# Last layer of a fused attention and mixture kernel: scores and peaks issued alternately on TensorE's row halves, each with a wait of its own

## The edit

`scores(n)` and `peak(m)`, which issued two products each after one wait for the later bank, become `score(n)` and `peak(m, r)`, which issue one product after a wait for its own bank. A new function issues four of them: score n (row half 0), peak (m, 1) (row half 1), peak (m, 0) (row half 0), score n + 1 (row half 1). Where m is 0, at a window's start, score n + 1 stands right behind score n, as before. The two peaks of a pair change places, in `k_order`, on TensorE and in VectorE's reductions; so a pair's first peak now waits for the reduction three places back, that is the second of the pair before the previous one, and its second peak for the first of the previous pair, where the pair before waited as a whole for the latter.

```diff
 def k_order(on):
-        out += [(2 * a, 0), (2 * a, 1)] if "next" in on else []
+        out += [(2 * a, 1), (2 * a, 0)] if "next" in on else []
...
-                def scores(n):
+                def score(n):
                     qc, kb, h = UNITS[n]
-                    wait(pe, s_used, win.s_done(n + 1) - S_BANKS)
-                    for r in range(2):
-                        rows = slice(64 * r, 64 * r + 64)
-                        pe.matmul(seat(n + r)[:, :], kT[rows, win.slot("own"), h // 2, kb * P:(kb + 1) * P],
-                                  qT[rows, win.slot("own"), h // 2, qc * HALF:(qc + 1) * HALF],
-                                  start=True, stop=True).then_inc(s_made, 1)
+                    rows = slice(64 * (h % 2), 64 * (h % 2) + 64)
+                    pe.matmul(seat(n)[:, :], kT[rows, win.slot("own"), h // 2, kb * P:(kb + 1) * P],
+                              qT[rows, win.slot("own"), h // 2, qc * HALF:(qc + 1) * HALF],
+                              start=True, stop=True).then_inc(s_made, 1)
...
-                def peak(m):
+                def peak(m, r):
                     j, g, half = PEAKS[m]
+                    slot = win.slot("next")
+                    rows = slice(64 * r, 64 * r + 64)
+                    pe.matmul(free_bank((m, r))[:, :], qT[rows, slot, g, j * P:(j + 1) * P],
+                              kT[rows, slot, g, half * HALF:(half + 1) * HALF], start=True, stop=True).then_inc(k_made, 1)
+
+                def scores_and_peaks(n, m):
+
+                    if "own" in win.on:
+                        score(n)
                     if m == 0:
-                        arrived(s_used, win.settled)
-                    slot = win.slot("next")
-                    wait(pe, k_used, win.k_done((m, 1)) - K_BANKS)
-                    for r in range(2):
...
+                        if "own" in win.on:
+                            score(n + 1)
+                        if "next" in win.on:
+                            arrived(s_used, win.settled)
+                    if "next" in win.on:
+                        peak(m, 1)
+                        peak(m, 0)
+                    if "own" in win.on and m:
+                        score(n + 1)
...
-                    if "own" in win.on:
-                        scores(H * a)
-                    if "next" in win.on:
-                        peak(2 * a)
+                    scores_and_peaks(H * a, 2 * a)
...
                 def peak(m):                      # VectorE
-                    for r in range(2):
+                    for r in (1, 0):
```

More of the change, by code:

```diff
@@ L1639, in k_order @@
     for a in range(GROUPS):
-        out += [(2 * a, 0), (2 * a, 1)] if "next" in on else []
+        out += [(2 * a, 1), (2 * a, 0)] if "next" in on else []
         out += misc(K_MISC, a, on)
-        out += [(2 * a + 1, 0), (2 * a + 1, 1)] if "next" in on else []
+        out += [(2 * a + 1, 1), (2 * a + 1, 0)] if "next" in on else []
     return out
@@ L2130, in free_bank @@
                     return p_k[win.k[name][1]]
-                def peak(m):
+                def peak(m, r):
                     j, g, half = PEAKS[m]
-                    if m == 0:
-                        arrived(s_used, win.settled)
-                    slot = win.slot("next")
-                    wait(pe, k_used, win.k_done((m, 1)) - K_BANKS)
-                    for r in range(2):
-                        rows = slice(64 * r, 64 * r + 64)
-                        pe.matmul(free_bank((m, r))[:, :], qT[rows, slot, g, j * P:(j + 1) * P],
-                                  kT[rows, slot, g, half * HALF:(half + 1) * HALF], start=True, stop=True).then_inc(k_made, 1)
+                    slot = win.slot("next")
[5 more added lines that the diff above has]
+                        score(n)
+                    if m == 0:
+                        if "own" in win.on:
[7 more added lines that the diff above has]
+                        score(n + 1)
                 def turn_o(i, half):
@@ L2247, in body @@
                 for a in range(GROUPS):
-                    if "own" in win.on:
-                        scores(H * a)
-                    if "next" in win.on:
-                        peak(2 * a)
+                    scores_and_peaks(H * a, 2 * a)
                     for name in misc(K_MISC, a, win.on) + misc(S_MISC, a, win.on):
                         use_misc(name)
[L2254 to L2257, removed]
+                    scores_and_peaks(H * a + 2, 2 * a + 1)
                     if "own" in win.on and a > 0:
@@ L2444, in body @@
                     if "next" in win.on and m == PAIRS // 2:
-                        dve.wait_ge(k_used, win.k_done((PAIRS // 2 - 1, 1)))
+                        dve.wait_ge(k_used, win.k_done((PAIRS // 2 - 1, 0)))
                         shift_most(nx, 0)
```

## The program it belongs to

```python
def _L3_attn_ref(x, W_qkv, b_qkv, W_proj, b_proj):
    b, n, e = x.shape                       # 64, 1024, 32
    qkv = (x @ W_qkv + b_qkv).reshape(b, n, H, D, 3)
    qkv = jnp.transpose(qkv, (4, 0, 2, 1, 3))
    q, k, v = (qkv[0], qkv[1], qkv[2])
    scores = jnp.einsum('bhnd,bhmd->bhnm', q, k) * scale
    att = jax.nn.softmax(scores, axis=-1)
    out = jnp.einsum('bhnm,bhmd->bhnd', att, v)
    out = jnp.transpose(out, (0, 2, 1, 3)).reshape(b, n, e)
    return out @ W_proj + b_proj
...
t = t + _L3_attn_ref(_ln_t(t), ...)
t = t + _L3_ffn_ref(_ln_t(t), ...)          # softmax router, two best of 8 experts
```

## The kernel as it stood

| | us |
|---|---|
| median of 3 runs | 6225.48 (6224.43 to 6227.87) |
| the profiled execution | 6216.34 |
| its span in the trace | 6214.5 |
| TensorE busy (matmul) | 5346.4 |
| VectorE busy | 4957.7 |
| ScalarE busy | 4801.7 |
| GpSimd busy | 3128.8 |

### One profiled run, no edit

The page is one execution under the profiler, slowest core; times in us unless marked ns, Lnnn a source line. Parts: engine busy times, 40 slices in busy tenths (PEclk is TensorE's granted clock), DMA queues, the critical chain, the costliest instruction groups (busy, mean ns, idle before and its releaser), DMA issues.

```text
span 6214.5 us, 145806 instructions
## 1 busy us (share of the span) xinstructions
PE 5346.4 (86%) x43064; PEld 2191.6 (35%) x43064; DVE 4957.7 (80%) x9330; ACT 4801.7 (77%) x8146; POOL 3128.8 (50%) x3692
## 2 busy tenths in 40 slices
PE   6649999999999998457999989998999899989997
PEld 5324444444444444442222222222222222222222
DVE  7837766767677675738999989999999899989995
ACT  1239989989899998215888888888888888888887
POOL 0037777777777776612444444444444344444443
PEclk9879999999999999677999999999999999999999
DMA  3010000000000000230000000000000000000000
GB/s 113 21 45 10 10 10 8 10 11 10 10 9 10 10 10 7 66 105 7 9 9 9 9 10 9 9 9 10 9 9 9 10 9 9 9 10 9 9 8 5
DMA packets 400111, 104.64 MB, mean 17 GB/s; under 512 B 348547, under 2 KB 398676, under 8 KB 398804
## 3 DMA queue, kind: packets, MB, share of 16 engines
q1 hardware_dynamic: 398163, 94.72, 7.1%
q10 hardware_dynamic: 1152, 0.05, 0.0%
HBM read 61.17 MB, written 33.56 MB: 15 GB/s over the span
## 4 chain that ended last, share of the span: by engine, by line
PE 24%; DVE 16%; issue 8%; ACT 3%; POOL 3%; DVEq 1%; DMA 0%; SPq 0%; ACTq 0%; POOLq 0%
DVE d_peaks L2296 12%; PE d_p_o L2124 7%; PE d_p_s L2111 5%; PE d_p_k L2140 5%; ACT d_wt L2007 2%; PE d_p_s L2213 2%; POOL d_rstd L1919 2%; PE d_p_s L2097 1%; PE d_p_s L2171 1%; PE d_p_s L2162 1%; DVE d_total L2306 1%; POOL d_xl L1923 1%; ACT d_answers L2003 1%; DVE d_rank L2388 1%; DVEq L2291 1%
## 5 line engine op out<-in xcount | busy, mean ns | idle before, releaser
L2296 DVE TENSOR_REDUCE d_peaks<-d_p_k 128x1 f32<-128x512 f32 x4096 | 2610.3, 683 | 242.8 <-PE d_p_k L2140 221.1
L2007 ACT ACTIVATE d_wt<-d_p_s 128x512 f32<-128x512 f32 x4096 | 2199.9, 616 | 416.0 <-PE d_p_s L2111 415.4
L771 ACT ACTIVATE b_wt<-b_sq 128x1024 f32<-128x1024 f32 (+3 forms) x1536 | 1240.0, 845 | 8.0 <-issue 8.0
L2124 PE MATMUL d_p_o<-d_wt,d_v_pad 128*32 128x512 f32 x8192 | 1095.5, 607 | 2.6 <-ACT d_o_sb L2012 1.9
L2140 PE MATMUL d_p_k<-d_kT,d_qT 64*128 64x512 bf16 x4096 | 800.8, 385 | 209.1 <-DVE d_peaks L2296 189.1
L680 POOL TENSOR_TENSOR b_sq<-b_sq 128x1024 f32<-128x1024 f32 (+1 forms) x512 | 849.6, 1680 | 234.4 <-DVE b_sq L995 234.4
L760 ACT ACTIVATE b_sq<-b_p_s 128x1024 f32<-128x1024 f32 (+2 forms) x1024 | 775.5, 757 | 180.2 <-PE b_p_s L831 173.3
L2111 PE MATMUL d_p_s<-d_qT,d_kT 64*128 64x512 bf16 x4096 | 801.4, 387 | 60.7 <-ACT d_wt L2007 40.4
L995 DVE TENSOR_TENSOR b_sq<-b_p_s,b_tri 128x1024 f32<-128x1024 f32 (+1 forms) x512 | 551.0, 1088 | 271.2 <-PE b_p_s L831 205.7
L1962 POOL TENSOR_TENSOR d_answers<-d_answers,d_mix 128x2048 f32<-128x2048 f32 x64 | 233.0, 3641 | 955.2 <-DVE d_mix L2397 955.2
L844 PE MATMUL b_p_o<-b_wt,b_v_pad 128*32 128x512 f32 (+2 forms) x6144 | 669.7, 508 | 1.9 <-ACT b_wt L771 1.0
(11 more groups left out here) (293 smaller groups left out, 7508.7 us busy)
## 6 DMA issues: line engine op xcount, KB each, us to landing
c_slots<-t SPq DMA_DIRECT2D x128, 128.0 KB, 2.5
a_xt<-in_x SPq DMA_DIRECT2D x4, 2048.0 KB, 14.7
a_w<-in_L_conv_W SPq DMA_DIRECT2D x64, 128.0 KB, 2.8
t<-a_rows SPq DMA_DIRECT2D x32, 256.0 KB, 2.4
b_x_in<-t SPq DMA_DIRECT2D x64, 128.0 KB, 2.7
t<-b_result SPq DMA_DIRECT2D x64, 128.0 KB, 2.2
t<-c_slots SPq DMA_DIRECT2D x64, 128.0 KB, 1.9
d_x_in<-t SPq DMA_DIRECT2D x64, 128.0 KB, 2.7
```

Source lines behind the costliest of these rows:

```text
L771: act.activation(wt[:, n % RING, :, 0:m], sq[:, n % SQ_RING, :, 0:m], ACT.Silu, scale=1.0 / D).then_inc(weighed, 1)
L2007: act.activation(wt[:, n % RING, :], tile(n)[:, :], ACT.Exp, scale=SCALE).then_inc(s_used, 1)
L2124: ins = pe.matmul(p_o[32 * h:32 * h + 32, :], v_pad[:, slot, kb, h, :], wt[:, (H * a + h) % RING, :], start=(kb == 0), stop=(kb == J - 1), ...
L2296: dve.tensor_reduce(peaks[:, m, r:r + 1], bank((m, r))[:, :], X, ALU.max).then_inc(k_used, 1)
```

## Forecast, written ahead of the run

VectorE, about 47.6 us of work a window, was the first floor, with 3.3 us of waiting to win. Terms 0.49 + 0.22 + 0.13 + 0.2 + 0.1 = 1.14, taken as 1.12 for 62 windows: 69 us, 6156; range 6090 to 6226.

## On the chip

Run time went down by 1.3%.

The changed kernel takes 6145.15 us (median of 4 runs, 6142.92 to 6147.3) against 6225.05 before: a ratio of 0.987 (95% interval 0.986 to 0.989), 80 us or 1.3% faster. The forecast was 6156. A later comparison, in a set of runs of its own, gave 0.988 (0.986 to 0.990), 74 us. The two profiled executions, spans of 6214.5 and 6145.6 us, differ by 69 us, which is the number that the sum was made for.

The account below looks back on a forecast made before the run.

Parts of the forecast that it names:

- groups 2 to 4: TensorE-limited stretch in the last layer's window: gain 0.49 us, of which 0.27 from (c) and 0.22 from (a).
- the small ones: Gains at six places where VectorE sets the ring, 0.2 us a window, and at group 2's wait behind `o1`, 0.1.
- Behind the experts' products: Groups 9 and 10, a wait at the end of a stretch of TensorE work: (a) once, 0.22 us a window.
- The window's end: Group 14 to the next window: of 0.3 us only 0.13 kept; TensorE's own work, with 0.05 to 0.1 of waits.
- The places: VectorE's waits for peaks, ten a window, become fewer and fall from 3.3 to about 2.2 us a window.
- (a): First peak beside the first score, a pair's pitch earlier: VectorE's next bank 0.22 us sooner, once per TensorE-limited stretch.
- (b): A peak no longer waits for two banks at once: 0.2 us a window at six places, 0.1 in group 2.
- (c): A score no longer waits for two banks at once: `add_up` starts 0.27 us sooner in groups 2 to 4.
- The register step between partners: Rival: at every pair of products the second comes 0.1 us late; 36 us slower, 6261; chance 10%.
- Setting these two against each other at nothing: Where a product waited, its partner comes up to 0.1 us later, but one step fewer follows the release; net nothing.
- The score held behind a peak: Rival: where ScalarE is full, peaks waiting for VectorE delay the second score; gain nearly gone, 12 us, 6213; chance 10%.
- the halves don't overlap: Rival: a score and a peak run one after the other; 14 us a window, over 800 us more; chance 2%.

Follow-up runs that it names:

- e2: The changed kernel's order (score, peak, peak, score) with the pair's waits of the kernel before: 6268.2 us, 1.009 of before.
- e4: The changed kernel, but the first peak waits for both peaks' banks again and scores keep their own waits: 6213.6 us, 1.000 of before.

## Looking back

### Why the prediction came out right, point by point

**The total.** 69 us were forecast from the trace; the traces give 69, the medians 80 and 74. The window was to be 50.6 us and is 50.67. That the trace's 69 is met to the microsecond is luck in part. The last layer's first product stands at 2804.8 us in the trace before and at 2811.4 in the changed kernel's, so the layer itself is 75.5 us shorter and 6.6 us are lost ahead of it, where the code is the same. In the 14 traces of this case, all with the same code ahead of the layer, this point lies anywhere from 2798.9 to 2814.2 us, so it differs from one execution to the next. What the sum should be held against is the layer's 75.5: about 68.5 for 63 windows (there are 63 with both streams full, not 62) at the 1.09 us of the regular ones, about 5.5 at the ends of the loop's body, which I had not forecast, and the rest at the layer's start and end.

**The stretches.** Counted from the window's start, the reduction at the end of groups 2 to 4 stood at 3815.74 - 3800.36 = 15.38 us and stands at 3798.09 - 3783.26 = 14.83: 0.55 earlier, where 0.49 and most of the small ones, 0.1 to 0.2, were forecast. Behind the experts' products it went from 34.78 to 33.96, 0.27 more (forecast 0.22 and some hundredths). The window's end adds 0.28 (forecast 0.13). This term was too small, and what was under-sized in it are the waits of "0.05 to 0.1 at two peak and two score pairs": groups 14 and 15 take 2.62 and 2.64 us now, which is TensorE's own work without a pause (3830.29 to 3832.93 from one `add_up` to the next); before it was 2.78 each, so 0.3 went and not 0.13.

**The places.** Fewer than ten, six; 2.4 us a window where I had said 2.2. That TensorE would wait for VectorE as before or more was wrong: 1.8 instead of 2.6 us of idle time. The first peak's bank is now freed one reduction sooner than the pair's was. By the distance of the later peak from the first score, which doesn't hang on how rows overlap, the lateness fell from 5.0 to 3.8 us a window. ScalarE's waits did not become more in number (12 a window in both), only shorter.

**Where the reasons were off.** The step "(a) + (b) + (c)", three gains side by side, is right as a sum for this change, and (b) + (c) measured 0.64 for 0.57, (a) on top of them 0.46 for 0.57. It is wrong as an account of which edit is worth what. Without (b) and (c), (a) is a loss of 0.8 us a window (e2), and without (b) alone nothing is won (e4), because a first peak that waits leaves the first score without a partner and the second too, and because in e2 steps stand between the two. I had priced the own wait of a peak by VectorE's hundredths alone. So the three terms gave the right sum for this change, but they are not three gains that can be had one by one.

**The rivals.** The register step between partners came true only where the prediction itself had put it: behind a second peak that has waited, 13 places a window, the score comes 0.08 us late, and the product itself starts 0.07 us sooner behind its release (0.06 for 0.13). Setting these two against each other at nothing was right. Elsewhere the step is covered, but only by a hair: one more moved the second score by 0.11 us and cost 63 us. The score held behind a peak did not show in the changed kernel, where ScalarE's line from 3829.09 to 3836.91 has no idle time; in e2 it is real. That the halves don't overlap fell: a score and a peak start within 0.01 us of each other, and four products take two pitches.

### What to carry to other kernels

Where two small products share TensorE's array, give each a wait on its own bank and put ahead the one whose bank is surely free: a product that waits in the first place of a pair costs its partner's share of the array as well, some 0.14 us here, and everything behind. Have the wait on the product, behind its register step, and not on the step: here the product then starts 0.06 us behind the release instead of 0.13. Price an order and its waits together; here the order alone was 52 us slower, the waits alone 48 us faster, both 74 to 80 faster. Count sequencer steps between partners even where none shows as a gap.

### What the runs showed that I had not expected

A register step of TensorE's sequencer comes about 0.11 us behind the one before it where steps follow each other closely. Two products on the two row halves take 0.22 us, and they have two such steps: the steps run at the pace of the products, which is why one more shows. One sequencer step more ahead of half of the products costs 16 ns each on average in the new order (1.0 us for 63) and 6 ns in the old one (0.36 for 64), although the step itself stands beside matmuls in the trace.

The window at the end of the loop's body and the one behind it are together longer than two regular ones, by 5.7, 4.0, 5.8 and 4.6 us in the trace before and by 3.5, 3.3, 3.9 and 3.9 in the changed kernel's. I did not forecast this; together it is 5.5 us of what the last layer gained. What makes that stop shorter wasn't looked into and stays open.
